# Local attention stack: order of rotations and additions, and the reciprocal norms seeded on ScalarE

### What is the reference?

```python
DIM, DEPTH, HEADS, DIM_HEAD, WINDOW = 128, 6, 16, 64, 32

def l2norm(t):
    return t / jnp.maximum(jnp.linalg.norm(t, axis=-1, keepdims=True), 1e-12)

def attn_layer(x, Wqkv, qs, ksc, Wo):
    q, k, v = jnp.split(x @ Wqkv, 3, -1)      # each to (b, heads, n, 64)
    q = l2norm(q) * qs
    k = l2norm(k) * ksc
    q = q * cos * scale + rotate_half(q) * sin * scale
    k = k * cos / scale + rotate_half(k) * sin / scale
    out = local_attention(q, k, v)            # softmax over this window of 32 and the last
    return out @ Wo

for i in range(DEPTH):
    x = attn_layer(shift_tokens(x), ...) + x
    x = ffn_layer(shift_tokens(x), ...) + x
```

### What was edited?

GpSimd's rotation of a pair of projections now waits for both cosines of that pair instead of for the copies. On VectorE, the first sum of squares moves ahead of the third cosine, both additions move behind the maxima, and the root chain moves behind the additions. The chain itself is split: VectorE forms `size` (4 times the sum of squares), ScalarE takes its logarithm and the exponential of minus half of that, and VectorE makes one Newton step from this seed, in three operations. Before, the seed came from integer arithmetic on the bits and two steps followed. The ScalarE table that is loaded ahead is that of the logarithm.

```diff
             def rotate(a, op):
-                need(pool, raw_ready, a, 2 * op + 2)
+                need(pool, u_ready, a, 2 * op + 2)
...
+            def seeds(a):
+                need(act, sized, a, 1)
+                need(act, rooted, a, 0)
+                act.activation(logs[:], size[:], ACT.Ln).then_inc(seeded.sem, 1)
+                need(act, seeded, a, 1)
+                act.activation(seed[:], logs[:], ACT.Exp, scale=-0.5).then_inc(seeded.sem, 1)
...
-                    act.preload_act_table(ACT.Exp)
+                    act.preload_act_table(ACT.Ln)
...
                 if a:
                     value(now, 1)
+                    seeds(a)
                 if b1:
                     exponentials(b1, 0)
                     exponentials(b1, 1)
...
             def roots(a):
+                need(dve, scaled[0], a, 0)
+                need(dve, scaled[1], a, 0)
+                need(dve, seeded, a, 2)
+                flat = inv[:].rearrange("p a h -> p (a h)")
+                dve.tensor_tensor(turn_a[:], seed[:], seed[:], ALU.mult).then_inc(rooted.sem, 1)
+                need(dve, rooted, a, 1)
+                dve.tensor_tensor(turn_b[:], turn_a[:], size[:], ALU.mult).then_inc(rooted.sem, 1)
+                need(dve, rooted, a, 2)
+                dve.scalar_tensor_tensor(out=flat, in0=turn_b[:], scalar=3.0, in1=seed[:], op0=ALU.subtract, op1=ALU.mult) \
+                    .then_inc(rooted.sem, 1)
+
+            def sizes(a):
                 need(dve, summed[0], a, 1)
                 need(dve, summed[1], a, 1)
-                need(dve, scaled[0], a, 0)
-                need(dve, scaled[1], a, 0)
...
+                need(dve, rooted, a, 0)
+                dve.tensor_scalar(size[:], ssq[:].rearrange("p a h -> p (a h)"), 1e-24, 4.0, ALU.max, ALU.mult) \
+                    .then_inc(sized.sem, 1)
...
                 if a:
+                    squares(a, 0)
                     cosine(a, 2)
-                    squares(a, 0)
-                    add_turned(a, 0)
                     cosine(a, 3)
                     squares(a, 1)
+                    sizes(a)
...
                 if b1_:
                     maxima(b1_)
...
                 if a:
+                    add_turned(a, 0)
+                    add_turned(a, 1)
                     roots(a)
                 if g and now.stage == 3:
                     settle_tile(g)
                 if b2_:
                     residual(b2_)
-                if a:
-                    add_turned(a, 1)
```

More of the change, by code:

```diff
@@ L1356 @@
 MADE = 20
-ROOT = 8
-MAGIC, NEAR_A, NEAR_B, SIZE = 1595998201.0, 2.414, 6.243999408, 36.06488151
-I32 = mybir.dt.int32
+ROOT = 3
 def local_stack(c, stream):
@@ L1387, in local_stack @@
         ssq = sb("ssq", [P, 2, H])
-        size, seed, near = (sb(n, [P, 2 * H]) for n in ("size", "seed", "near"))
+        size, seed, logs = (sb(n, [P, 2 * H]) for n in ("size", "seed", "logs"))
         turn_a, turn_b = sb("turn_a", [P, 2 * H]), sb("turn_b", [P, 2 * H])
@@ L1417, in local_stack @@
         summed = [G(f"ssq_summed{m}") for m in range(2)]
-        rooted = G("qk_rooted", ROOT)
+        rooted, sized, seeded = G("qk_rooted", ROOT), G("qk_sized"), G("qk_seeded", 2)
         added, scaled = ([G(f"{n}{m}") for m in range(2)] for n in ("rot_added", "qk_scaled"))
@@ L1949, in squares @@
                 need(dve, sq_ready, a, 2 * m + 2)
-                need(dve, rooted, a, 1 - ROOT)
+                need(dve, sized, a, 0)
                 dve.reduce_sum(ssq[:, m, :], sq[:, 2 * m:2 * m + 2, :].rearrange("p a (h d) -> p (a h) d", d=DH), AX.X) \
@@ L2091, in local_stack @@
             s.end(DEPTH)
-        for s in (xsT_ready, proj, raw_ready, sq_ready, u_ready, rot_ready, v_copied, *summed, rooted, *added, *scaled,
+        for s in (xsT_ready, proj, raw_ready, sq_ready, u_ready, rot_ready, v_copied, *summed, rooted, sized, seeded, *added, *scaled,
                   q_turned, q_copied, k_turned, k_copied, ktail, s_done, maxd, exp_ready, totd, inv_ready, PT_done,
```

### What does the profiler show before the change?

The page is one execution under the profiler, slowest core; times in us unless marked ns, Lnnn a source line. Parts: engine busy times, 40 slices in busy tenths (PEclk is TensorE's granted clock), DMA queues, the critical chain, the costliest instruction groups (busy, mean ns, idle before and its releaser), DMA issues. The chain is left out here.

```text
span 6656.3 us, 212423 instructions
## 1 busy us (share of the span) xinstructions
PE 5814.7 (87%) x78176; PEld 3437.3 (52%) x78176; DVE 5445.3 (82%) x9914; ACT 4031.7 (61%) x8862; POOL 2855.6 (43%) x3081
## 2 busy tenths in 40 slices
PE   6996888888889888888888888868999949998888
PEld 2443556555556555555565556633444423434555
DVE  7886999999999999999999999977666568874444
ACT  3664677777777777777777777745444435662221
POOL 1323666666666666666666666620211212230000
PEclk8998999999999999999999999989999978999999
DMA  3110222222222222222222222214222121110000
GB/s 76 42 37 22 73 57 58 71 60 58 59 69 62 60 62 69 57 57 71 63 56 59 69 60 60 59 55 150 72 74 67 50 55 42 40 33 29 0 0 13
DMA packets 326522, 370.40 MB, mean 56 GB/s; under 512 B 80208, under 2 KB 219600, under 8 KB 325584
## 3 DMA queue, kind: packets, MB, share of 16 engines
q1 hardware_dynamic: 325584, 357.87, 20.9%
HBM read 115.64 MB, written 39.85 MB: 23 GB/s over the span
## 5 line engine op out<-in xcount | busy, mean ns | idle before, releaser
L1611 POOL TENSOR_TENSOR rot_local<-raw_local,tab_local 128x512 f32<-128x512 f32 x768 | 1254.2, 1658 | 133.2 <-ACT raw_local L1813 119.4
L1652 PE MATMUL pA_local<-wqkv_local,xsT_local 128*128 128x512 f32 x2304 | 1196.0, 615 | 79.7 <-issue 60.6
L1619 POOL TENSOR_TENSOR qk_local<-qk_local,inv_local 128x1024 f32<-128x1024 f32 x384 | 733.2, 1909 | 1089.0 <-DVE inv_local L1975 905.2
L1936 DVE TENSOR_TENSOR qk_local<-raw_local,tab_local 128x512 f32<-128x512 f32 x768 | 1059.9, 1399 | 3.2 <-ACT raw_local L1813 3.2
L1853 ACT ACTIVATE pr_local<-pS_local,mx_local 128x64 f32<-128x64 f32 x3072 | 648.1, 366 | 69.4 <-DVE mx_local L1987 68.5
L1813 ACT ACTIVATE raw_local<-pA_local 128x512 f32<-128x512 f32 x768 | 459.1, 640 | 378.1 <-PE pA_local L1652 357.4
L1981 DVE TENSOR_TENSOR qk_local<-qk_local,rot_local 128x1024 f32<-128x1024 f32 x384 | 654.8, 1705 | 6.0
L857 DVE TENSOR_REDUCE peaks_low_rank<-ring_low_rank 128x1 f32<-128x512 f32 (+3 forms) x608 | 398.2, 663 | 268.2 <-PE ring_low_rank L743 156.1
L943 ACT ACTIVATE prob_low_rank<-s_low_rank 128x1024 f32<-128x1024 f32 (+3 forms) x384 | 310.1, 811 | 418.8 <-PE s_low_rank L793 387.7
L1652 PEld LDWEIGHTS pA_local<-wqkv_local,xsT_local 128*128 128x128 f32 x2304 | 372.6, 192 | 256.8 <-issue 213.2
L1686 PEld LDWEIGHTS pT_local<-ident,qk_local 128*128 128x128 f32 x3072 | 363.1, 143 | 261.4 <-issue 164.8
(11 more groups left out here) (404 smaller groups left out, 12106.3 us busy)
## 6 DMA issues: line engine op xcount, KB each, us to landing
v_local<-vt_local SPq DMA_DIRECT2D x3072, 64.0 KB
scratch_low<-split_low_rank SPq DMA_DIRECT2D x64, 384.0 KB, 2.6
k_low_rank<-scratch_low SPq DMA_DIRECT2D x128, 128.0 KB
q_low_rank<-scratch_low SPq DMA_DIRECT2D x32, 384.0 KB
k_mha<-scratch_mha SPq DMA_DIRECT2D x96, 96.0 KB
wqkv_local<-in_local_wqkv SPq DMA_DIRECT2D x36, 256.0 KB, 4.1
k_rope<-scratch_mha SPq DMA_DIRECT2D x96, 96.0 KB
q_low_rank<-scratch_low SPq DMA_DIRECT2D x32, 256.0 KB
```

Of the source, the lines that this page charges most:

```text
L1611: ins_ = pool.tensor_tensor(ro[:, :, m * half:(m + 1) * half], rw[:, :, (1 - m) * half:(2 - m) * half], sine, ALU.mult)
L1619: pool.tensor_tensor(part, part, inv[:, m, :].unsqueeze(2).broadcast_to([P, H, DH]), ALU.mult).then_inc(scaled[m].sem, 1)
L1652: pe.matmul(bank_of(now, "p", j)[:], xsT[a.s % 4][:, 0:P], wqkv[:, j * CW:(j + 1) * CW], start=True, stop=True) \
L1936: dve.tensor_tensor(qk[a.s % 2][:, j, :].rearrange("p (h d) -> p h d", d=DH), raw[:, j, :].rearrange("p (h d) -> p h d", d=DH), table, ALU ...
```

### How fast was the old version?

| what | value |
|---|---|
| time, median of 3 runs (lowest to highest) | 6653.15 us (6652.44 to 6653.36) |
| time of the profiled execution | 6658.01 us |
| its span in the profile | 6656.3 us |
| granted TensorE clock, mean | 0.965 of full speed |
| TensorE busy | 5814.7 us (87%) |
| VectorE busy | 5445.3 us (82%) |
| ScalarE busy | 4031.7 us (61%) |
| GpSimd busy | 2855.6 us (43%) |

### What was expected?

VectorE, the bound at 19.2 us per tile, would give way to TensorE (17.0 us busy, 2.2 idle). Waits of 171 us in 192 tiles plus perhaps 30 made about 200 us less: 6450 us, 8 in 10 between 6370 and 6560.

### Did it help?

The kernel now needs 5.9% more time.

The change made the kernel slower: 7046.09 us median of 4 runs (7035.05 to 7059.15), against 6652.8 us, ratio 1.059 (95% interval 1.058 to 1.061). 393 us were added where 200 us less had been forecast.

A forecast was written before the change was run, and what follows sets the result against it.

The forecast's parts named there:

- the two new ScalarE operations: Logarithm and seed exponential, ahead of the attention exponentials: counted as nothing, since those wait for the maxima anyway.
- its way to the slower side: Two table loads per tile between maxima and exponentials: 490 us against a gain of 200, about 6900 us; all slower outcomes 0.11.
- The price of a load: On ScalarE, between maxima and exponentials: each table load costs 1.28 us, two per tile, 490 us in 192 tiles.
- The relief of VectorE: VectorE per tile: cosines and additions freed from GpSimd's rotations and a shorter root chain leave about 16 us needed.
- the prediction's own terms: VectorE per tile: 3.6 us off cosines and additions, 0.8 us off the root, 1 to 1.5 us given back to GpSimd's scalings.
- The term for the shorter root chain: VectorE's root chain going from eight small operations to four, 0.19 us each plus a gap: some 0.8 us less per tile.
- What the relief brings: TensorE's waits for exponentials and scaled queries and keys go: 171 us in 192 tiles, perhaps 30 us more, about 200 us.

The follow-up runs named there:

- the order alone: The kernel before with the change's new order of rotations, sums of squares, additions and root, but the old root of eight VectorE operations and no logarithm: 6595.58 us, ratio 0.990.

### Why was the prediction wrong?

**The main cause.** In three tiles of four two table loads of ScalarE, and in the fourth one, stand in front of the exponentials for which TensorE waits. Taking out those loads alone, by loading one table set that holds both functions, brought the changed kernel from 7046 to 6607 us; putting two loads per tile into the kernel before, alone, brought it from 6662 to 7065 us. The prediction counted nothing for the two new ScalarE operations, a logarithm and an exponential, since they stand ahead of the attention exponentials, "which wait for the maxima anyway". That step failed, and so did its reason: in the kernel before ScalarE's exponentials waited for VectorE's maxima for only 49.0 of 3000 us, and in the changed kernel not at all, while TensorE's wait for the exponentials went from 111.2 to 374.6 us. The row of the kernel before, 1000 to 4000 us:

```profile
ACT pr_local L1853 <- DVE mx_local L1987: 49.0, 66, 1.9
```

Even with no load at all the two operations were not free: they put 0.38 us between the value copy and the exponentials (0.88 us in place of 0.50), and TensorE's wait for the exponentials was 123.2 us with them and 73.3 us with the order alone.

The prediction had the loads as its way to the slower side, at about 6900 us, and gave all slower outcomes together 0.11. Its parts add up to 6943 us (490 us for the loads against a gain of 200 us). Measured were 439 to 448 us for the loads, near the forecast, and 55 us of gain without them.

The Trainium skill, in "ScalarE: Activation LUTs", section "Table sets: the hidden batching unit", says that a logarithm followed by an exponential costs one load, since one set has both. The trace of the change has 336 loads in the places of the two functions: a preload for the logarithm did not bring in that set; loading it by name did, and then there were none. The same page's section "What ACT_TABLE_LOAD costs" states about 1283 ns for the load itself and about 2.66 us for a whole switch with a drain. The rows agree with the first, 1283 ns each. The second does not show here: from the start of a load to the next operation it was 1.30 us, and a load added 1.05 to 1.31 us to the kernel's time.

**The price of a load** was taken as its own length, 1.28 us, all of it exposed. The size came out about right: 1.05 us each with two per tile added to the kernel before, 1.18 us with one per tile in the new order, 1.31 us in the changed kernel. That is partly luck, as the price has two parts and the prediction had one. With two loads per tile added to the kernel before, TensorE's idle time per tile rose from 2.2 to 3.4 us, 0.59 us for a load, and its busy time from 17.0 to 18.0 us, 0.51 us for a load, with the granted clock of the stretch at 0.93 in place of 0.99. So about half of each load did not show as idle time of TensorE, and slower matmuls cost nearly as much again. In the changed kernel, against the same kernel without the loads, TensorE's idle time per tile went from 1.9 to 3.4 us, its busy time from 17.2 to 17.9 us and the clock from 0.98 to 0.94. Over 192 tiles that is about 283 us of waiting and 134 us of slower matmuls, some 416 of the 431 us between the two profiled executions. These are sums from one trace of each kernel; the clock's share was not tried apart from the waiting. ScalarE was idle for a fifth of the changed kernel's stretch, but most of that lay ahead of its copies of what TensorE had projected (275.7 us ahead of the value copies, 283.9 us ahead of those of queries and keys), and less than 8 us between the value copy and the exponentials.

**The relief of VectorE** was forecast in the right direction and nearly in size. Without the loads, the cosines took 0.77 us and the additions 1.22 us (1.40 and 1.70 before), and VectorE was busy 14.8 us per tile; with the new order and the old root it was 15.5 us, from 18.5 us. Forecast was about 16 us, but the prediction's own terms (3.6 and 0.8 us gained, 1 to 1.5 us given back) lead from 18.5 us to 15.1 to 15.6 us. The term for the shorter root chain was too large: 0.8 us forecast, but the four operations took 1.14 us where the eight had taken 1.5 us. Of the four, `size` (VectorE's scaling of the sums of squares) took 0.58 us on average, against 0.17 us in the kernel before, where no rotation runs beside it. Two rows of the changed kernel without its loads show what held it up:

```profile
2164.08 2.49 POOL L1609 TENSOR_TENSOR rot_local<-raw_local,tab_local 128x512 f32<-128x512 f32 x2 [1.23 <-DVE qk_local L1942]
2165.33 1.27 DVE L1976 TENSOR_SCALAR size_local<-ssq_local 128x32 f32<-128x32 f32 x1 [0.20 <-DVE ssq_local L1957]
```

It ended at 2166.60, right behind the rotations (2166.57). The reductions that form the sums of squares (1.21 us) and the normalization (0.68 us) took the same time in both orders; one such reduction that ran wholly beside a rotation took 1.22 us. The Trainium skill, in "SBUF — State Buffer", section "SBUF: two separate sides", says that a VectorE operation with two SBUF inputs, or in a perf mode that uses two ports, and a GpSimd operation hold a shared pair of ports in turns, each for its whole length. The traces agree: cosines and additions, which have two SBUF inputs, became shorter, a rotation on GpSimd did too (1.66 to 1.27 us), and `size` ended with the rotation. In which mode `size` ran is not shown.

**What the relief brings** was sized 3 to 4 times too large: about 200 us forecast, 55 us measured without the loads and 66 us (ratio 0.990) with the order alone. The step said that TensorE's waits for exponentials and scaled queries and keys, 139 us in 156 tiles, would go once VectorE had room. They did not: 123.2 us in 157 tiles without the loads, 73.3 + 41.7 us in 158 tiles with the order alone. The exponentials waited for VectorE's maxima only now and then (49.0 us in 156 tiles before, nothing in either kernel with the new order). What remains is ScalarE's own chain, the second value copy (which waits for TensorE's last projection) and then 16 exponentials, 3.4 us. Cutting those to four wide operations shows that they count: TensorE's wait for them went to nothing and some 40 us came off in the new order, while in the old one the wait went too (111.2 to 5.5 us) and no time came off, as VectorE set the tile there. Most of the rest of TensorE's idle time with the order alone is "issue", in which the profile names no engine that was waited for (98.7 + 57.8 us in its two largest places, of 306 us idle), and most of what the shorter exponentials freed went over to the next wait, the scaled queries and keys (41.7 to 98.4 us). With the order alone, the tile is 19.0 us, of which TensorE works 17.05 us: VectorE had been the bound, with TensorE right behind it.

Left open: what the two halves of the order, the rotations' wait and the place of the additions, bring by themselves; and why the kernel before became 0.2% slower with the shorter exponentials. For the second the record shows only that the granted clock was lower in each of its ten executions (0.956 to 0.960, against 0.963 to 0.967) and that TensorE's waits went over to others, among them those for VectorE's gates (24.6 to 56.5 us) and for the scaled queries and keys (27.8 to 56.1 us).

### What carries over to other kernels?

Where two functions of ScalarE alternate in a loop, count the table loads in the trace before anything else, and load by name a set that holds both, if there is one. In this kernel a load cost 1.05 to 1.31 us of the kernel's time, close to its full length, where another engine waits for what ScalarE does next, though ScalarE was idle for a fifth of the time elsewhere. When an engine is relieved, the gain is bounded by what the next engine is busy, plus those of its waits that do not come from the relieved engine; follow each wait one step further back (here to a value copy and 16 exponentials on ScalarE) before counting it as gained. GpSimd's rotations stood well beside reductions and operations that read PSUM, and badly beside additions and products from SBUF and beside the small operation on the sums of squares.

### What did the runs show of the hardware?

After a wait of 3.55 us for exponentials TensorE's clock was down. The stretches around it in the changed kernel (us, busy us and instructions of the five engines, granted clock, DMA):

```profile
2222.50:2226.40 3.90, 0.36 (x1) 0.00 (x0) 1.14 (x6) 3.89 (x19) 2.47 (x2) 0.94 0.40 97
2226.40:2227.40 1.00, 0.99 (x5) 0.99 (x6) 1.00 (x1) 0.93 (x2) 1.00 (x1) 0.50 0.00 0
2227.40:2228.60 1.20, 1.20 (x6) 1.11 (x5) 1.17 (x4) 0.78 (x2) 0.29 (x1) 0.50 0.00 0
2228.60:2230.00 1.40, 1.40 (x6) 0.59 (x5) 0.54 (x1) 0.45 (x2) 0.78 (x1) 0.72 0.00 0
```

The clock is at half, 1.2 of 2.4 GHz, when TensorE starts again, stays there for at least 2.2 us and rises in the next 1.4 us (0.72 on average) while TensorE works. Eight transposes took 1.97 us there. They took 1.09 us in the kernel before, after 0.66 us of waiting, and 1.09 us in another tile of the changed kernel, after 1.90 us of waiting. Over the changed kernel's steady stretch the granted clock was 0.94 in place of 0.99. Three kernels line up: 0.98, 0.95 and 0.94 with waits for exponentials of 123, 263 and 375 us in 3000 us. This wait is not all that the clock follows, as the kernel before had 0.99 with 111 us of it and, with the wide exponentials, 0.98 with 5.5 us. With the loads, a stall that repeats in every tile was paid partly a second time, in slower matmuls.

The time of one and the same kernel also goes with its clock: the changed kernel without its loads took 6588, 6606, 6608 and 6628 us in its four executions, at mean granted clocks of 0.964, 0.962, 0.961 and 0.958.

Four exponentials of 128x256 took less than 16 of 128x64: 0.48 us each, 1.9 us in all if laid end to end, against 3.4 us.
